# Expert products two blocks apart, masks ahead of row maxima, and another spread of the expert blocks

## The diff under test

The second product of block k is issued behind the first product of block k + 2 instead of k + 1, with three buffers of gated units instead of two; the last two second products of a tile stand after the similarities. VectorE takes the four masks of a half ahead of all row maxima. The first product of a tile's block 0 moves ahead of the weighted values of the first half. `FILL` is spread anew: two blocks of tile g after the first scores, two of tile f after the first transposes.

```diff
-        hidden = [sb(f"hidden{n}", [P, TOK]) for n in range(2)]
+        hidden = [sb(f"hidden{n}", [P, TOK]) for n in range(3)]
...
-        FILL = [("half0", "ret", 2),
-                ("half1", "scores", 2), ("half1", "sims", 2), ("half1", "probs", 1), ("half1", "ret", 1),
+        FILL = [("half0", "probs", 2), ("half0", "ret", 2),
+                ("half1", "scores", 2), ("half1", "sims", 1), ("half1", "probs", 1),
                 ("joint", "begin", 1), ("joint", "inverse", 1), ("joint", "project", 1),
                 ("joint", "variance", 1), ("joint", "late", 1), ("joint", "after", 1),
-                ("half0", "scores", 1), ("half0", "sims", 1)]
+                ("half0", "scores", 2)]
...
                 if k >= 1:
                     hidden_of(f, k)
-                    from_experts(f, k - 1)
+                if k >= 2:
+                    from_experts(f, k - 2)
...
-                mm(Y[:, :], vals_sb[:, k, :], hidden[k % 2][:, :],
+                mm(Y[:, :], vals_sb[:, k, :], hidden[k % 3][:, :],
...
                     if g is not None and h == 0:
+                        from_experts(g, BLOCKS - 2)
                         from_experts(g, BLOCKS - 1)
...
+                    if f is not None and h == 0:
+                        hidden_of(f, 0)
                     fill(part_, "probs")
...
-                    if f is not None and h == 0:
-                        hidden_of(f, 0)
                     fill(part_, "ret")
...
-                if k >= 2:
-                    dve.wait_ge(pe_y, 16 * f + k - 1)
-                v.scalar_tensor_tensor(out=hidden[k % 2][:, :], in0=HB[k % 2][:, :], scalar=0.0,
+                if k >= 3:
+                    dve.wait_ge(pe_y, 16 * f + k - 2)
+                v.scalar_tensor_tensor(out=hidden[k % 3][:, :], in0=HB[k % 2][:, :], scalar=0.0,
...
-                        mask(h, 0)
-                        mask(h, 1)
+                        for r in range(QUADS):
+                            mask(h, r)
                         largest(h, 0)
-                        mask(h, 2)
                         largest(h, 1)
-                        mask(h, 3)
+                    mine = tile_at(part_, "scores", f, g)
+                    blocks = list(blocks_at(part_, "scores"))
+                    if mine is not None:
+                        gate_block(mine, blocks[0])
+                    if a is not None:
                         largest(h, 2)
-                    fill(part_, "scores")
-                    if a is not None:
                         largest(h, 3)
+                    if mine is not None:
+                        gate_block(mine, blocks[1])
```

More of the change, by code:

```diff
@@ L246, in tile_at @@
         def tile_at(part_, step, f, g):
-            return g if part_ == "joint" or (part_, step) in (("half0", "scores"), ("half0", "sims")) else f
+            return g if part_ == "joint" or (part_, step) == ("half0", "scores") else f
         @block.sync
```

## What the kernel has to compute

```python
x = layernorm(x + attention(x))                  # 16 heads of 8, causal softmax
x = layernorm(x + retention(x, ctx))             # 16 heads of 8, decayed similarities, gated
gates = sigmoid(x @ expert_sel.T)                # 32 experts
gate_full = only the 4 largest gates of a token, 0 elsewhere
h = relu(einsum('nd,edf->nef', x, keys)) * gate_full[:, :, None]   # 64 units an expert
x = layernorm(x + einsum('nef,efv->nv', h, values))
```

## Baseline

| What | Value |
|---|---|
| Time, median of three runs | 1102.32 us (1095.64 to 1103.77) |
| The profiled execution's own time | 1105.83 us, span 1104.0 us |
| TensorE matmul busy | 902.0 us, 82% |
| VectorE busy | 759.0 us, 69% |
| ScalarE, GpSimd busy | 371.1 us (34%), 347.4 us (31%) |
| Second expert product, line 387 | 284.3 us busy, 89.3 us idle before it |
| Chain that ended last | TensorE 53%, VectorE 26%, issue 11% |
| Granted TensorE clock, mean | 0.933 of full speed |

### Its profile

How to read it: one execution, slowest core, us unless ns; L and a number is a source line. 1 busy time by engine, 2 the same in 40 slices (tenths; PEclk the granted TensorE clock), 3 DMA queues, 4 the chain that set the end, 5 groups by cost and what they waited for, 6 DMA issues and landing times.

```text
span 1104.0 us, 26075 instructions
## 1 busy us (share of the span) xinstructions
PE 902.0 (82%) x10128; PEld 571.1 (52%) x10128; DVE 759.0 (69%) x1846; ACT 371.1 (34%) x787; POOL 347.4 (31%) x278
## 2 busy tenths in 40 slices
PE   3667698797979889797888879798888979887886
PEld 2445455454655555465555546465555546554543
DVE  2567677667686867767776786768687686776543
ACT  2334324234342333434242343334233343322110
POOL 4252415224141522414152432415152241413000
PEclk8677899898999999899999999899999999899988
DMA  4010614417062351707144170705325070713452
GB/s 163 1 30 11 150 26 104 91 29 164 4 140 49 87 106 29 163 10 152 31 110 82 42 150 27 165 0 131 62 76 117 29 164 0 157 26 85 81 124 50
DMA packets 59469, 88.81 MB, mean 80 GB/s; under 512 B 3376, under 2 KB 21936, under 8 KB 59184
## 3 DMA queue, kind: packets, MB, share of 16 engines
q1 hardware_dynamic: 59440, 88.41, 36.3%
HBM read 83.15 MB, written 5.24 MB: 80 GB/s over the span
## 4 chain that ended last, share of the span: by engine, by line
PE 53%; DVE 26%; issue 11%; ACT 5%; DMA 3%; DVEq 1%; SPq 1%; POOL 1%; ACTq 0%
PE expert_sum L387 15%; DVE probs L800 5%; DVE hidden L699 5%; DVE simT L824 4%; PE ret L329 3%; PE attn L329 3%; PE hid L373 2%; ACT probsT L628 2%; PE attn L357 2%; PE hid L375 2%; PE hid L374 2%; PE attn L344 2%; DMA gate_bc<-gate_rows 2%; DVE row_max L805 2%; PE attn L519 2%
## 5 line engine op out<-in xcount | busy, mean ns | idle before, releaser
L387 PE MATMUL expert_sum<-hidden,vals_sb 128*128 128x512 f32 x512 | 284.3, 638 | 89.3 <-DVE hidden L699 85.3
L699 DVE SCALAR_TENSOR_TENSOR hidden<-hid,gate_bc 128x512 f32<-128x512 f32 x256 | 171.2, 683 | 103.3 <-PE hid L375 97.4
L898 POOL TENSOR_TENSOR probs<-probs,row_max 128x512 f32<-128x512 f32 x128 | 133.2, 1043 | 187.2 <-DVE row_max L805 175.8
L387 PEld LDWEIGHTS expert_sum<-hidden,vals_sb 128*128 128x128 f32 x512 | 95.3, 198 | 150.4 <-DVE hidden L699 123.1
L878 POOL TENSOR_TENSOR k_exp<-kT,const 128x1024 f32<-128x1024 f32 x32 | 60.0, 1896 | 344.2 <-ACT kT L585 344.2
L373 PE MATMUL hid<-x2T_hi,keys_hi 128*128 128x512 f32 x256 | 162.4, 634 | 0.8 <-DVE h_tok L839 0.8
L612 ACT ACTIVATE probs<-probs 128x512 f32<-128x512 f32 x128 | 80.7, 630 | 227.3 <-POOL probs L898 227.3
L374 PE MATMUL hid<-x2T_lo,keys_hi 128*128 128x512 f32 x256 | 104.5, 408 | 0.0
L375 PE MATMUL hid<-x2T_hi,keys_lo 128*128 128x512 f32 x256 | 104.1, 407 | 0.0
L805 DVE TENSOR_REDUCE row_max<-probs 128x8 f32<-128x512 f32 x128 | 86.0, 675 | 0.0
L833 DVE TENSOR_REDUCE row_sum<-probs 128x8 f32<-128x512 f32 x128 | 78.9, 675 | 0.7 <-ACT probs L612 0.6
(11 more groups left out here) (114 smaller groups left out, 1581.0 us busy)
## 6 DMA issues: line engine op xcount, KB each, us to landing
gate_bc<-gate_rows SPq DMA_DIRECT2D x32, 1024.0 KB, 13.7
gate_bc<-gate_rows SPq DMA_DIRECT2D x64, 256.0 KB, 4.6
gate_bc<-gate_rows SPq DMA_DIRECT2D x32, 512.0 KB, 8.6
xT<-in_x_turned SPq DMA_DIRECT2D x16, 256.0 KB, 2.6
x_tok<-in_x SPq DMA_DIRECT2D x16, 256.0 KB, 3.1
cT<-in_ctx_turned SPq DMA_DIRECT2D x16, 256.0 KB, 2.7
out<-out_tok SPq DMA_DIRECT2D x16, 256.0 KB, 8.7
gate_bc<-in_keys SPq DMA_DIRECT2D x1, 1024.0 KB, 9.4
```

Source lines behind the costliest of these rows:

```text
L387: mm(Y[:, :], vals_sb[:, k, :], hidden[k % 2][:, :], start=(k == 0), stop=(k == BLOCKS - 1)).then_inc(pe_y, 1)
L699: v.scalar_tensor_tensor(out=hidden[k % 2][:, :], in0=HB[k % 2][:, :], scalar=0.0, in1=gate_bc[:, k, :], op0=ALU.max, op1=ALU.mult).then_i ...
L898: gp.tensor_tensor(s, s, top, ALU.subtract).then_inc(shifted, 1)
```

## On the chip

New time over old: 0.912, so faster.

The changed kernel takes 1003.44 us (median of 4 runs, 999.13 to 1007.55) against 1100.49 us for the kernel before on the same chips: the ratio is 0.912, with a 95% interval of 0.907 to 0.918. The forecast was 1024 us, between 998 and 1060.

What follows compares the result with a forecast made beforehand. TensorE sets the pace, held up by VectorE: 7.8 us of waits less a new 2.0 us leave 5.8 us a turn, times 14 is 81 us, 1102 - 81 = 1021, taken as 1024 us for semaphores and shifted copies; range 998 to 1060.

Steps and rivals of the forecast that it cites:

- 7.8 us of removed waits: TensorE's waits per turn, 2.5 us for masks and 5.3 us for gated blocks; most should go.
- 2.0 us for one new wait: First half: block 0's first product, ahead of the weighted values, waits for h_tok, 577.3 against TensorE's arrival near 575.3.
- 14 turns: Thirteen full turns and parts of the others, each saving 5.8 us, 81 us in all.
- the waits that a turn carries: TensorE's total waits, 40.3 us for masks and 85.3 us for gated blocks, spread over sixteen turns: about 7.8 us each.
- the credit to the masks: Before the similarities: fourth mask ends near 568.2, about 3 us of products stand ahead, so the 2.29 us wait goes.
- A rival was the clock: Named with the experiments, without a chance: the gain is TensorE's clock, which rose once it idled less.

## Afterwards

### Why the prediction was right, and where its terms were off

The forecast was 1024 us, the time is 1003.4 us: the direction, the range and the mechanism hold, the gain was 20 us larger than forecast. The sum was 7.8 us of removed waits less 2.0 us for one new wait, 5.8 us a turn, times 14 turns.

1. The main cause is the lag: the second product of a block is issued two blocks behind the first, so that TensorE no longer stands at a block that VectorE has not gated. With the lag and the three buffers alone on the kernel before, the time fell from 1102.3 to 1018.3 us, and TensorE's wait for gated blocks from 85.3 to 4.3 us. With the lag taken out of the changed kernel it rose from 1003.4 to 1079.7 us and that wait from 10.8 to 69.3 us. By both ways the lag is worth 76 to 84 of the 97 us, what the clock did included. Between turns at full clock, where the clock has no part, the lag alone takes 62.47 - 56.86 = 5.6 us off, and the whole change 6.3.

2. The forecast said that most of TensorE's 7.8 us of waits in a turn (2.5 for the masks, 5.3 for gates) should go. They did: in all, 85.3 became 10.8 us and 40.3 became 7.1.

3. It charged 2.0 us a turn for a new wait, since block 0's first product now stands ahead of the weighted values and must wait for the sum into h_tok. The wait is there, in the named place, but it is 19.5 / 15 = 1.3 us. The sum is ready 11.6 us after the first mask, and 11.5 were forecast; TensorE arrived 10.3 us after it, and the forecast had 9.5. A second new wait, 8.5 us in all for the decayed similarities, was not foreseen. The two together are 28 us, and the forecast had 14 x 2.0 = 28 us for one; that these agree is luck.

4. The term that was too small is the waits that a turn carries. The forecast spread their totals over sixteen turns, which gave 7.8 us. A steady turn of the kernel before at full clock, from 502.6 to 565.1, has 8.9 us of them (us in total, times, longest us):

```profile
PE expert_sum L387 <- DVE hidden L699: 6.6, 5, 2.5
PE attn L357 <- DVE probs L800: 2.3, 1, 2.3
```

In the changed kernel 0.8 us for gates is left of them, and 1.4 us for h_tok and 0.6 us for the decayed similarities are new: 8.9 - 2.8 = 6.1 us, of the 6.3 us that a full-clock turn lost. The average over sixteen came out lower in part because a turn at a lower clock shows less waiting. These are the same product in a turn at full clock, which begins at 502.88, and in one at a mean of 0.95, which begins at 565.35:

```profile
511.83 1.13 PE L387 MATMUL expert_sum<-hidden,vals_sb 128*128 128x512 f32 x2 [1.81 <-DVE hidden L699]
...
571.97 1.91 PE L387 MATMUL expert_sum<-hidden,vals_sb 128*128 128x512 f32 x2
574.29 1.13 PE L387 MATMUL expert_sum<-hidden,vals_sb 128*128 128x512 f32 x2 [0.41 <-DVE hidden L699]
```

The matmuls before it are slower, the wait is 0.41 us instead of 1.81, and the product begins just as long after the start of the turn (8.95 and 8.94 us). Seven of the eleven steady turns before ran at a mean of 0.95 to 0.97 and took 63.1 to 64.2 us where a full-clock turn took 62.5; the changed kernel has none, and the forecast gave the clock no term. On average over the steady turns 63.2 became 56.2 us, 7.1 us where 5.8 were forecast.

5. The step that failed is the credit to the masks. The forecast let the wait of 2.29 us before the similarities go because the fourth mask ends near 568.2 and because two blocks of products are put ahead of it, and counted the 2.5 us of a turn's waits for masks among those that go. With masks and maxima alternating as before, everything else changed, the kernel took 999.75 us against 1003.44, the same within the intervals, although TensorE then waits 0.71 and 0.41 us for masks in each turn. Those waits for masks, 25.2 us in all instead of 7.1, come in place of later ones: the 10.8 us for gates are gone in that kernel, and of the 8.5 us for decayed similarities 0.8 are left. What fills the place before the similarities is the spread: two blocks of products, 3.3 us of TensorE's work, now stand there instead of one.

6. The spread is the second cause: with the old list of blocks and block 0 behind the weighted values the changed kernel took 1027.6 us, 24 us more; the lag and the new spread without the masks give the whole gain. Most of what the spread is worth in a steady turn goes through the clock: with the old spread a turn took 56.52 us at full clock, 0.4 us more than with the new one, but ten of eleven ran at a mean of 0.97 and took 58.00 us. The two profiled executions, 31.7 us apart, have 18.8 us of that in these eleven turns and the rest in the first and last ones.

7. The third buffer is not needed. With two buffers and the same order of issue the time is 1003.40 us.

8. A rival was the clock: TensorE's busy time fell by 902.0 - 870.1 = 32 us for the same 10128 matmuls. But with useless matmuls in the two longest waits of the kernel before, the clock stood at full speed in every steady turn, at a mean of 0.958 against 0.961 in the changed kernel, and the time fell by 0.45% only (1101.5 to 1095.6 us by the medians). The Trainium skill (Trainium Kernel Development and Optimization, section Performance Expectations) calls matmul busy time a bad measure of how close a kernel is to its roofline, because matmuls are pipelined. This case agrees that it is a bad measure, since padding raised TensorE's busy time from 902 to 928 us and the time fell; the reason given no run here tests.

What stays open is how the 24 us of the spread split between its parts, the blocks behind the scores, those behind the first transposes and block 0 ahead of the weighted values; they were not run apart. Nor was the place of the gates among the row maxima, which changed too and stayed changed in the runs with the old spread and with the alternating masks.

### What to carry to other kernels

When two engines hand a unit of work to and fro (product, gate, product) and each shows waits for the other while neither is full, issue the return one unit later before touching anything else: the order of issue was worth some 80 of 1100 us here, an added buffer nothing. A wait that is removed on an engine pays only if the engine does not wait for the same partner a few instructions later; follow the stretch to the next wait before booking it. Waits that are to be booked per turn are read from one steady turn at full clock, not from totals: here 8.9 us against 7.8. And idle time on the busiest engine is better filled with work that is due anyway than with padding: blocks whose inputs were ready took the full-clock turn from 56.9 to 56.1 us, useless matmuls left it at 62.5.

### What the runs showed of the hardware

The same wait on TensorE can be followed by a lower granted clock or not. In the changed kernel with the old spread of blocks a wait of 2.14 us for a gated block stood in all eleven steady turns. In the first, the pair of matmuls behind it took 1.02 us and the turn ran at 1.00; in the ten that followed the pair took 1.91 or 1.92 us, and in one of them the granted clock was 0.52 for 3.3 us. In the kernel with the lag alone a wait of 2.27 or 2.28 us before the similarities stood in all eleven; seven ran at a mean of 0.97, with 0.50 for 2 us behind that wait in one, and four at 1.00. What decides it no run shows. The Trainium skill (TensorE: Matmul & The Clock Gate, Part 1) gives the array two clocks, 1.2 and 2.4 GHz, chosen by how busy it has lately been; the granted 0.50, and 1.92 against 1.02 us for one pair, agree with two such levels.

What a lower clock costs depends on where it falls. In the turn of the kernel before at a mean of 0.95 the matmuls were busy 55.53 - 52.68 = 2.9 us longer than in the turn at 1.00, and the turn took 1.0 us more: the first slow stretch was taken up whole by a wait for VectorE that was due anyway. With the lag alone 53.15 - 51.81 = 1.3 us more of busy time cost 0.4 us, for the wait of 0.96 us that follows in a full-clock turn was gone in the slower one. With the old spread the clock fell behind the longest wait of the turn, with only 0.3 us of waits for VectorE after it, and 53.64 - 52.01 = 1.6 us more cost 1.5. Padding that held the clock at 1.00 left the turn of the kernel before at 62.4 to 62.5 us.
